# The mask of dropped scores written by GpSimd one head later, and the score copy moved behind the selection

## The diff under test

GpSimd gets the mask: in slot n, between the corrections of the two halves of the slot, it writes the mask of head n-1. Each threshold goes into one of four buffers instead of a single one. VectorE's copy of head n+4 moves from ahead of the selection of head n to behind it, and waits for the mask of head n-1; the fetch of a flag from TensorE (fetch_far) moves from the start of a slot to the end of the slot before it.

```diff
@@ -54,6 +54,7 @@
 COPY_AHEAD = 4
 S_AHEAD = COPY_AHEAD + 1
 NS = COPY_AHEAD + 1
+NT = 4
 NR = 12
 NM = 5
 NP = 3
@@ -390,7 +391,7 @@
         far_rows = sb("far_rows", [1, NR])
         tops = sb("tops", [P, 8 * ROUNDS])
         pick = sb("pick", [P, WINDOW])
-        thr = sb("thr", [P, 8])
+        thr = sb("thr", [P, NT, 8])
         drop = sb("drop", [P, NM, N], BF16)
         row_max = sb("row_max", [P, NR, 2])
         neg32 = sb("neg32", [P, G])
@@ -948,6 +949,15 @@
                     nc.gpsimd.tensor_scalar(far[:, r:r + 1], rank[:, r:r + 1], rank[:, r:r + 1], FAR, ALU.mult, ALU.is_gt)\
                       .then_inc(s["limit_set"], 1)
 
+            def mark_dropped(n):
+
+                width = (n // H + 1) * P
+                pool.wait_ge(s["thr_ready"], n + 1)
+                if n >= NM:
+                    pool.wait_ge(s["emptied"], marks["turned", n - NM])
+                nc.gpsimd.tensor_scalar(drop[:, n % NM, 0:width], scores[:, n % NS, 0:width], thr[:, n % NT, 0:1], TAKEN, ALU.is_lt,
+                                        ALU.mult).then_inc(s["drop_ready"], 1)
+
             def negate(n):
 
                 g = n // G
@@ -988,6 +998,8 @@
                 for half in range(2):
                     for head, j in counts_in(n, half):
                         correct(head, j)
+                    if half == 0 and 0 <= n - 1 < HEADS:
+                        mark_dropped(n - 1)
                 if 0 <= n + COPY_AHEAD < HEADS and (n + COPY_AHEAD) % G == G - 1:
                     negate(n + COPY_AHEAD)
                 for r, t in stages_at(n):
@@ -1068,6 +1080,8 @@
 
                 if n >= NR and n % G == 0:
                     dve.wait_ge(s["neg_ready"], (n - NR) // G + 1)
+                if n >= NS:
+                    dve.wait_ge(s["drop_ready"], n - NS + 1)
                 for i, (c0, cw) in enumerate(chunks(n)):
                     dve.wait_ge(s["sfilled"], copies[0] + 1)
                     nc.vector.tensor_scalar(scores[:, n % NS, c0:c0 + cw], sring[copies[0] % SRING][:, 0:cw], 0.0, None, ALU.add,
@@ -1109,7 +1123,8 @@
                     dve.wait_ge(s["copied"], copied_upto(n))
                     largest(n, link, ROUNDS)
 
-                    link(nc.vector.tensor_scalar(thr[:, 0:1], tops[:, TOPK - 1:TOPK], MASK / 2, None, ALU.max))
+                    nc.vector.tensor_scalar(thr[:, n % NT, 0:1], tops[:, TOPK - 1:TOPK], MASK / 2, None, ALU.max)\
+                      .then_inc(s["thr_ready"], 1)
                 else:
                     dve.wait_ge(s["limit_set"], counted_upto(n, COUNTS - 1))
 
@@ -1143,12 +1158,7 @@
 
                     link(nc.vector.scalar_tensor_tensor(pick[:, :], k["place"][:, :], rank[:, r:r + 1], tops[:, 0:WINDOW],
                                                         ALU.is_lt, ALU.subtract, reverse1=True))
-                    link(nc.vector.max(thr[:, :], pick[:, :]))
-                if n >= NM:
-                    dve.wait_ge(s["emptied"], marks["turned", n - NM])
-                nc.vector.tensor_scalar(drop[:, n % NM, 0:width], sc, thr[:, 0:1], TAKEN, ALU.is_lt, ALU.mult)\
-                  .then_inc(s["drop_ready"], 1)
-                dve.wait_ge(s["drop_ready"], n + 1)
+                    nc.vector.max(thr[:, n % NT, :], pick[:, :]).then_inc(s["thr_ready"], 1)
 
             def stage(r, t):
                 if r == 0:
@@ -1224,10 +1234,6 @@
             for q in range(QSTAGES - 1):
                 qstage(q, 0)
             for n in range(-S_AHEAD, SLOTS):
-                if H <= n < HEADS:
-                    fetch_far(n)
-                if 0 <= n + COPY_AHEAD < HEADS:
-                    copy_scores(n + COPY_AHEAD)
                 for r, t in stages_at(n):
                     stage(r, t)
                 for q, t in qstages_at(n):
@@ -1235,11 +1241,15 @@
                         qstage(q, t)
                 if 0 <= n < HEADS:
                     select(n)
+                if 0 <= n + COPY_AHEAD < HEADS:
+                    copy_scores(n + COPY_AHEAD)
                 for r, t in stages_at(n):
                     late(r, t)
                 for q, t in qstages_at(n):
                     if q == 2:
                         qstage(q, t)
+                if H <= n + 1 < HEADS:
+                    fetch_far(n + 1)
 
 
 def program(nc, w, out):
@@ -1273,7 +1283,7 @@
         setup_block(nc, w, k)
         names = ["filled", "emptied", "dfilled", "drained", "sfilled", "copied", "moments_ready", "scale_ready", "normed",
                  "rope_ready", "parts_ready", "stacked", "form_ready", "guess_ready", "counted", "limit_set", "max_ready",
-                 "neg_ready", "drop_ready", "exped", "pv_done", "o_ready", "low_ready", "low_exped", "feat_sum", "feat_ready",
+                 "neg_ready", "thr_ready", "drop_ready", "exped", "pv_done", "o_ready", "low_ready", "low_exped", "feat_sum", "feat_ready",
                  "x3_ready", "gated", "out_ready", "pool_step", "dve_step", "redo_step"]
         sems = {"x_loaded": [ctx.enter_context(nc.semaphore(f"x_loaded{t}")) for t in range(T)],
                 "out_stored": [ctx.enter_context(nc.semaphore(f"out_stored{i}")) for i in range(2)]}
```

## What the kernel has to compute

```python
scores = (q_re . k_re + q_im . k_im) / sqrt(16) * exp(log_decay)      # 16 heads, causal
attn = softmax(scores)
kk = ceil(0.0487 * 1024)                                              # 50 keys are kept in a row
vals, _ = top_k(attn, kk)
masked = attn * (attn >= vals[..., -1:])
attn = masked / max(masked.sum(-1), 1e-9)
x = x + (attn @ v) @ Wo
x = x + butterfly_ffn(layernorm(x))
x = x + layernorm(linear_attention(layernorm(x)))
x = x + routed_ffn(layernorm(x))                                      # one of 8 experts a row
```

## Where the time went without the edit

| | before |
|---|---|
| median of 3 runs | 4916.02 us (4912.63 to 4918.35) |
| profiled execution | 4925.04 us, span 4923.5 us |
| busy: TensorE, VectorE, ScalarE, GpSimd | 77%, 72%, 50%, 36% of the span |
| mean granted TensorE clock | 0.715 |
| VectorE: the mask | 512 times, 268.9 us |
| VectorE: copies of scores | 768 chunks, 400.5 us |

### Its profile

The page is one execution under the profiler, slowest core; times in us unless marked ns, Lnnn a source line. Parts: engine busy times, 40 slices in busy tenths (PEclk is TensorE's granted clock), DMA queues, the critical chain, the costliest instruction groups (busy, mean ns, idle before and its releaser), DMA issues. The chain is left out here.

```text
span 4923.5 us, 71675 instructions
## 1 busy us (share of the span) xinstructions
PE 3790.6 (77%) x22960; PEld 3111.8 (63%) x22960; DVE 3568.8 (72%) x9074; ACT 2438.7 (50%) x5230; POOL 1765.0 (36%) x3873
## 2 busy tenths in 40 slices
PE   0023899999973789998984589998996488899997
PEld 0012677777862577777873477777874267777786
DVE  8978777888716877788824877788841877888861
ACT  0002666666521566667621466666631366666652
POOL 8742544332201544333201444433210354433210
PEclk9995677777666677777666577776676567767777
DMA  4100000000000000000000000000000000000000
GB/s 154 69 30 1 1 3 3 3 2 2 2 2 8 1 3 4 3 2 3 1 3 8 1 4 3 3 2 1 2 2 9 1 1 3 4 3 2 2 2 3
DMA packets 22754, 44.38 MB, mean 9 GB/s; under 512 B 4972, under 2 KB 18813, under 8 KB 19713
## 3 DMA queue, kind: packets, MB, share of 16 engines
q1 hardware_dynamic: 12784, 31.99, 1.8%
q10 hardware_dynamic: 9490, 6.87, 0.5%
HBM read 34.66 MB, written 4.19 MB: 8 GB/s over the span
## 5 line engine op out<-in xcount | busy, mean ns | idle before, releaser
L598 PEld LDWEIGHTS ps_o<-v,probs 128*128 128x128 f32 x4608 | 782.4, 257 | 168.3 <-ACT probs L798 100.4
L598 PE MATMUL ps_o<-v,probs 128*128 128x17 f32 x4608 | 814.3, 316 | 89.5 <-ACT probs L798 71.1
L790 ACT ACTIVATE signs<-scores,limit 128x256 bf16<-128x256 f32 (+6 forms) x896 | 743.3, 830 | 259.4 <-POOL limit L944 112.4
L798 ACT ACTIVATE probs<-ring 128x512 f32<-128x512 f32 (+3 forms) x768 | 373.3, 486 | 807.5 <-PE ring L577 773.6
L1124 DVE MAX8 tops<-rest 128x8 f32<-128x256 f32 (+6 forms) x896 | 741.7, 828 | 30.9
L944 POOL TENSOR_SCALAR limit<-sums,step_size,limit 128x1 f32<-128x1 f32 x448 | 202.5, 452 | 1239.9 <-ACT signs L790 1239.9
L576 PE MATMUL ring<-qT,kT 128*128 128x128 bf16 x2304 | 436.7, 269 | 111.2 <-issue 106.4
L577 PE MATMUL ring<-identb,drop 128*128 128x128 bf16 x2304 | 440.4, 271 | 0.0
L790 ACT ACTIVATE signs<-scores,first_limit 128x256 bf16<-128x256 f32 (+6 forms) x448 | 371.1, 828 | 106.4 <-DVE scores L1073 57.0
L547 PE MATMUL sring<-kT,qT 96*128 96x512 bf16 (+3 forms) x768 | 269.8, 413 | 195.7 <-DVE scores L1073 192.1
L1073 DVE TENSOR_SCALAR_CACHE_REDUCE scores<-sring 128x512 f32<-128x512 f32 (+3 forms) x768 | 400.5, 545 | 7.2 <-PE sring L550 4.5
(11 more groups left out here) (196 smaller groups left out, 7878.4 us busy)
## 6 DMA issues: line engine op xcount, KB each, us to landing
up_w<-in_up_w SPq DMA_DIRECT2D x10, 1024.0 KB, 4.7
down_w<-in_down_w SPq DMA_DIRECT2D x10, 1024.0 KB, 6.8
w<-in_W ACTq DMA_DIRECT2D x2, 2048.0 KB
X<-in_x SPq DMA_DIRECT2D x32, 128.0 KB, 2.1
out<-X SPq DMA_DIRECT2D x32, 128.0 KB, 1.7
m_up<-in_W_exp SPq DMA_DIRECT2D x1, 1024.0 KB, 5.1
down_a<-in_W_conT SPq DMA_DIRECT2D x1, 1024.0 KB, 8.8
w_qkv<-in_WqkvT ACTq DMA_DIRECT2D x1, 768.0 KB
```

The lines of the kernel that those rows point to most:

```text
L598: last = nc.tensor.matmul(ps_o[:, h, :], probs[:, pv[0] % NP, j * P:(j + 1) * P], k["v0"][:, kt, h, :], start=(kt == 0), stop=(kt == t))
L790: nc.scalar.activation(signs[:, 0:width], scores[:, n % NS, 0:width], ACT.Sign, bias=at, scale=-1.0, accum_out=sums[:, n % NR, j:j + 1]).t ...
L798: nc.scalar.activation(probs[:, ex[0] % NP, 0:cw], ps[:, 0:cw], ACT.Exp, scale=1.0 / SCALE)\
```

## Timing with the edit

Run time went up by 33.4%.

The changed kernel takes 6563.6 us (median of 4 runs, 6561.5 to 6565.5) against 4917.2 us: 1.334 times the time before (95% interval 1.332 to 1.337), 1646 us more. The profiled execution has a span of 6560.0 us. As a share of the span three engines are less busy than before: TensorE 63%, VectorE 51%, ScalarE 37%. GpSimd rose to 43%.

The account below looks back on a forecast made before the run. Wide slots bound by a loop from TensorE's scores through GpSimd's mask to VectorE's copy: 640 us plus 80 for stages, 720 against 555 a batch, 660 us more in four, perhaps 50 back; 5500 us, range 5130 to 5820.

Parts of the forecast that it names:

- the ring: Wide tiles, once a slot: TensorE's scores, exponentials, counts, corrections, mask, next copy; 10.5 us at 896 keys, 8.6 to 11.4 by width.
- the rival that the prediction named: ScalarE's counts run ahead of the copies, the loop never closes, about 4850 us; chance 0.05 of faster by over 0.2%.
- A turn of the ring costs 10.5 us at 896 keys, and the change 165 us a batch: Wide slots: 8.3 us scores to last correction, mask 1.2, copy 0.7, handovers 0.3; 720 us against some 555 a batch.
- GpSimd writes the mask in some 1.2 us at 896 keys: Mask on GpSimd: 1.2 us a head at 896 keys, estimated from 0.68 us at 512 columns.
- Slots with stages add some 20 us a tile: Slots with 32 matmuls of 5.9 us and Gelus: three such a tile and smaller ones add 20 us, 80 us in all.
- Before, the copy waited for none of this; what counts is the new order: Tiles 4 to 7, two score banks: VectorE's next copy now waits for exponentials, counts, corrections and mask; before, for none.
- VectorE's 0.69 us is worth little: VectorE gives up the mask, 0.69 us a head at 896 keys; it does not end these slots, so little gain.
- Narrow tiles give perhaps 50 us back: The narrow tiles, which have slack, were to return perhaps 50 us of the 660 us lost in four batches.

## Afterwards

### Why the prediction had the direction right and the size wrong

The forecast was 5500 us, 5130 to 5820; it took 6564 us. The main cause of the measured outcome is that VectorE's copy of the scores comes late, and TensorE, with two banks for the two chunks of a wide head (640 keys and more), can't score the next head without it: its wait for copies went from 192 to 1661 us, against 1646 us lost. The copy is late twice over. It waits for GpSimd's mask of an earlier head, and it stands behind VectorE's selection:

| step, each with the ones above it | time | difference |
|---|---|---|
| kernel before | 4917 us | |
| copy behind the stages (work of the other layers), flag fetched at the end of the slot | 4993 us | +76 us |
| copy behind the selection too | 5917 us | +924 us |
| mask on GpSimd, in the head's own slot | 5708 us | -209 us |
| mask one head later: the changed kernel | 6564 us | +856 us |

The kernel before took 4917 to 4926 us in the comparisons, so the first step may be 67 us. The differences hold for this order of steps; the mask one head later was not tried with the copy ahead of the selection.

The engines work in slots, each on one head or more in a fixed order, and the other layers' work lies in some of the slots as stages. Two steps of the prediction failed: the terms of the ring that it added up were too small, and a second loop, through the selection, was left out.

- *A ring closes through scores, exponentials, counts, corrections, mask and copy, once a slot.* It leads from TensorE over ScalarE and GpSimd to VectorE and back. Right, and shown: the changed kernel has it in that order, 8.05 us from the scores to the last correction (8.3 forecast), and the mask ended VectorE's wait at the first copy of 224 of the 256 wide heads. With the mask written in its own slot, nothing else changed, 856 us come back and VectorE's wait for the mask falls from 1289 to 14 us. So the rival that the prediction named, a ring that never closes and some 4850 us, did not come about.
- *A turn of the ring costs 10.5 us at 896 keys, and the change 165 us a batch.* This step failed in size. In the last batch, from the first mask of the tile with 640 keys to the last mask, 555 us became 908 us: 353 us lost in place of 165 (the forecast set 720 us for 64 slots against 555 us that hold 63). In the tile of 896 keys the forecast makes 16 * 10.5 + 20 = 188 us; it took 253 us. Of the 65 us between them the mask is 34 us (16 * 2.1) and the slots with stages are 38 us, while the other links took 6 us less, as an estimate from the next two points.
- *GpSimd writes the mask in some 1.2 us at 896 keys.* Mis-sized: 3.30 us. The estimate was taken from a multiplication by constants. By width the difference is 1.6 to 2.4 us a slot (2.45 and 3.72 us measured at 640 and 1024 keys, 0.85 and 1.35 us by the estimate's rate), 126 us for the 64 wide slots of a batch, an estimate of some 500 us in four. With a mask of 128 keys in the ring, 0.75 us and so shorter than forecast, the kernel took 6104 us: 460 us less, and still 24% over the kernel before. So the slow mask is a part and not the cause. The Trainium skill ("GPSIMD Engine Reference", section 4.1, Engine selection) has VectorE as the place for elementwise work (add, mul, max), GpSimd about half as fast for two inputs and near line rate for one. The trace agrees with the choice and not with the rate, and the measurement decides: with one input tensor GpSimd was 3302 / 686 = 4.8 times slower.
- *Slots with stages add some 20 us a tile.* Mis-sized too. In the tile of 896 keys a plain turn of the ring is 12.2 us and 16 slots took 253 us, so the slots with stages add 253 - 16 * 12.2 = 58 us. The forecast took a stage's 32 matmuls at 5.9 us; another stage's 32 took 11 us in the changed kernel, and the Gelus follow in the same ring.
- *Before, the copy waited for none of this; what counts is the new order.* Half of it was seen. The sum priced the new wait of the copy for the mask and left out its new place behind the selection, which is the other step that failed. The move of the copy alone, with VectorE still writing the mask, costs 995 us, more than the whole loss forecast (584 us), and 924 of them come back when the copy alone is put ahead of the selection. TensorE's product for a stage, VectorE's part of the stage, selection (5.8 us at 896 keys) and copy become one row between two turns of TensorE. In the changed kernel this loop lies beside the ring and is mostly the shorter one: in a plain slot of 896 keys the selection ended 3.3 us before the copy could start. What it adds there is not shown. It is what stays when the ring is opened: 5708 us, some 790 us over the kernel before.
- *The flag behind the scores.* VectorE fetches a flag for each head from TensorE, which makes it behind the scores. The forecast did not speak of it; as a second theory it was tried and fell. TensorE making the flag ahead of the scores gave back 197 of the 995 us, and 92 us in the changed kernel.
- *VectorE's 0.69 us is worth little.* With the copy behind the selection it was worth more: the mask taken off VectorE, and kept out of the ring, gave 209 us, since what VectorE does ahead of the copy is then TensorE's wait: its wait for copies fell from 1081 to 883 us.
- *Narrow tiles give perhaps 50 us back.* Wrong in sign: in the last batch the tiles of 256, 384 and 512 keys grew by 11, 6 and 41 us, and that of 128 shrank by 2 us, some 220 us lost in four batches.

TensorE's granted clock fell with it, from 0.72 to 0.59 in the tile of 896 keys, and its busy time in the whole kernel grew from 3791 to 4146 us. No run here holds the clock fixed, so its share of the loss stays open.

### What to carry to other kernels

A copy that frees a bank belongs at the front of its engine's order. Behind a selection of 5.8 us it made TensorE, which fills the bank, wait for the selection, and cost 924 us, though TensorE was busy for 69% of that kernel and VectorE for 61%. Before work moves to an idle engine, follow what waits for its result and what its order puts ahead of it, and price every loop that closes in one slot. Opening the longest one shows the next: with the mask out of the ring 856 of the 1646 us came back, and some 790 us stayed. And take the rate of an operation on GpSimd from a row with the same operation and operands.

### What the runs showed of the hardware that was not expected

GpSimd's tensor_scalar that compares with one threshold a row took 727 ns at 128, 2068 ns at 512 and 3723 ns at 1024 columns, 3.34 ns a column, while one that multiplies by constants and writes the same type took 624 ns at 512 columns. Whether the comparison or the threshold from memory makes the difference is not shown. VectorE took 753 ns for the same mask at 1024.

TensorE's matmuls got slower as it waited more. The stretch of the tile with 896 keys before and after (us, busy us of PE, PEld, DVE, ACT and POOL, granted clock, DMA share, GB/s):

```profile
4480.20:4628.50 148.30, 136.57 (x873) 113.94 (x872) 127.28 (x272) 98.36 (x184) 55.58 (x127) 0.72 0.01 2
```

```profile
5956.56:6209.78 253.22, 162.15 (x876) 130.04 (x876) 119.36 (x257) 99.70 (x184) 103.02 (x144) 0.59 0.00 1
```

The same matmuls (873 and 876 in the records) kept TensorE busy for 162.2 us in place of 136.6 us, while its busy share fell from 92% to 64%: the granted clock of 0.59 is a mean over the stretch, nearer to the lower of the two levels (1.2 and 2.4 GHz) than the 0.72 before.
